# A gated four-layer block on 8 cores: the second expert matrix is sent after the first, and the last tile's expert outputs go to another bank

## The chip, the cores and the metric

The kernel runs on all 8 cores of one Trainium2 chip. Each core has TensorE (PE, matrix products), VectorE (DVE), ScalarE (ACT), GpSimd (POOL) and SyncE (SP, which here only issues transfers). Every core runs the same program on an eighth of the batch, with no traffic between the cores. The metric is device time in microseconds (us) of the slowest core.

## The reference: what is computed

The input is 64 sequences of 64 tokens with 256 features, and a context of 64 features for each token. Four layers follow one another, each a gated residual on a layer norm:

```
x = x + tanh(g_xattn[0]) * L0_xattn(layernorm(x), ctx)     # 32 heads of 8, softmax over 64 keys
x = x + tanh(g_ffn[0])   * L0_ffn(layernorm(x))            # ternary weights, rounded activations
x = x + tanh(g_xattn[1]) * L1_xattn(layernorm(x), ctx)     # 16 heads in a latent space of 64
x = x + tanh(g_ffn[1])   * L1_ffn(layernorm(x))            # 8 experts of 176 units, top 2
```

The change touches the last layer only:

```
scores = xf @ gate_w.T + gate_b + bias
comb   = gates of the two best experts, 0 elsewhere
h      = silu(einsum('td,ehd->teh', xf, w1) + b1)
y      = einsum('teh,edh->ted', h, w2) + b2
out    = einsum('ted,te->td', y, comb)
```

## The kernel before

A core has 8 sequences, that is 512 tokens, held as TILES = 4 tiles of P = 128 tokens in `xs`. All four layers run over these four tiles, and tiles of neighbouring layers overlap. The stages of a layer are small functions `f(t, p)` with t the tile and p = t % 2 the half of a double buffer. For each engine `in_order` takes a hand-written table, a stage with one number for each of its calls, and emits the calls in the order of the numbers. Each engine works through its queue in that order, and waits on semaphores (`wait_ge`) where a stage needs another engine's result.

The products of the last layer are made to full precision from two fp16 parts of each operand, high and low. The expert matrices come from memory as fp32 `w1f` and `w2f` (1408 KB each), into a part of the arena that is free once the weights of the third layer have been multiplied together. SyncE issues both transfers in `expert_weights` (L454 to L461), at the end of its queue and ahead of the four `results`. Both wait for the products of the third layer's weights (m_bh, m_bl) and raise one semaphore, `ld_w1`, by 16 each. ScalarE makes the high parts in `w1_high` (L787, two calls, one per half of the features) and `w2_high` (L792, two calls), VectorE the low ones in `w1_low` (L1853) and `w2_low` (L1859). The first call of `w1_high` waits for `ld_w1` at 32, that is for both matrices, and the other three need no wait of their own.

In ScalarE's order `w1_high` has the numbers 94 and 99, among stages of the third layer. Around its first call stand `l_qevac(1)` (L879) at 89, `l_exps(0)` (L898 and L903) at 90, `l_exps(1)` at 93, then `normalise` (L230) for the last tile at 95, `l_qevac(1)` at 96, `l_tevac` (L871) at 97 and `l_exps(0)` (L898) of the third tile's turn at 98. `w2_high` has 116 and 133.

The last layer on PE, for each tile: `e_hid(c)` makes the hidden units in three chunks c of 4, 4 and 3 blocks of 128 (L1431), `e_combT` transposes the gates into bank 7 (L1413), from where ScalarE copies them out (`e_ctev`, L945, which raises `e_cte`), `e_spread(c)` spreads them over the units (L1453), and `e_outp(c)` multiplies with w2 (L1471 for the bias, L1474 for the blocks, three matmuls each). Between spread and output the units are scaled by VectorE (`e_scale`, L1841), their high parts copied by ScalarE (`e_high`, L969) and their low parts made by GpSimd (`e_low`, L686, which raises `e_hs`, one per chunk). The output of a tile is gathered in `bank[6]`, and VectorE's `e_final` (L1848) adds it to `xs` and raises `e_x`, which releases the result's transfer (L466). `bank` is the eight banks of PSUM, 512 fp32 for each partition.

Since all tiles' outputs use bank 6, `e_outp(0)` of tile t waits for `e_x` of the tile before. On PE the numbers at the end are: `e_spread(1)` of the last tile at 243, `e_outp(2)` of the third tile at 244, `e_spread(2)` of the last at 245, and the three `e_outp` of the last tile at 246, 247 and 248. On VectorE `e_final` of the third tile has 201 and stands between `e_scale(1)` (200) and `e_scale(2)` (202) of the last.

Of the kernel before, what the change touches and what calls it, by code (L numbers as in the profile page):

```python
# [7 lines left out]
ALU = mybir.AluOpType  # L8
# [8 lines left out]
P = 128  # L17
ALL_BATCH, SEQ, D = 64, 64, 256
BATCH = ALL_BATCH // CORES
TILES = BATCH * SEQ // P  # L20
# [32 lines left out]
GATES = 32  # L53
# [26 lines left out]
def build(nc, d, out):  # L80

    with ExitStack() as ctx:
        def sb(name, shape, dt=F32):
            return ctx.enter_context(nc.sbuf_tensor(name, shape, dt))

        def sem(name):
            return ctx.enter_context(nc.semaphore(name))


        xs = sb("xs", [P, TILES, D])  # L90
# [28 lines left out]
        g3s = sb("g3s", [P, 2])  # L119
# [17 lines left out]
        w2T = sb("w2T", [P, 2, EB, D], F16)  # L137
        gw16 = sb("gw16", [P, 2, 2, EXPERTS], F16)
        gb8 = sb("gb8", [P, EXPERTS])
        b2s = sb("b2s", [3 * GATES, 3, D], BF16)  # L140
# [5 lines left out]
        bank = [ctx.enter_context(nc.psum_tensor(f"bank{i}", [P, 512], F32)) for i in range(8)]  # L146
# [71 lines left out]
        def normalise(a, ln, read):  # L218
# [17 lines left out]
        ld_early, ld_tables, ld_late, ld_halves, ld_ctx, ld_kT, ld_kTs, ld_w1, ld_bias = (sem(f"ld_{n}") for n in (  # L236
            "early", "tables", "late", "halves", "ctx", "kT", "kTs", "w1", "bias"))
# [108 lines left out]
        cT16 = m4.take([2, P], BF16)  # L346
        hs = m4.take([2, 2, EB * P], F16)
# [7 lines left out]
        CHUNKS4 = [(0, 4), (4, 8), (8, EB)]  # L355
        HID4 = [3, 4]
        SPREAD4 = [0, 5]

        def diagonal(matrix, part, r):

            return matrix[64 * r:64 * r + 64, :, part, :, 64 * r:64 * r + 64]
# [23 lines left out]
        def _(sp):  # L385
# [68 lines left out]
            def expert_weights(k, p):  # L454

                sp.wait_ge(m_bh, GROUPS)
                sp.wait_ge(m_bl, GROUPS)
                if k == 0:
                    sp.dma_start(w1f, d["w1T"]).then_inc(ld_w1, 16)
                else:  # L460
                    sp.dma_start(w2f, d["w2T"]).then_inc(ld_w1, 16)  # L461

            def results(t, p):
# [16 lines left out]
                (rope_swapped, (19,)),  # L480
                (rope_keys, (21,)),
                (expert_weights, (24, 25)),
                (results, (26, 27, 28, 29)))
            sp.wait_ge(e_out, 16 * TILES)
# [252 lines left out]
        def _(a):  # L737
# [45 lines left out]
            def w1_high(c, p):  # L783

                if c == 0:
                    a.wait_ge(ld_w1, 32)
                a.activation(w1T[:, 0, c], w1f[:, c], ACT.Copy, scale=S_W1).then_inc(w_hi, 1)  # L787

            def w2_high(c, p):

                part = slice(0, 6) if c == 0 else slice(6, EB)
                a.activation(w2T[:, 0, part], w2f[:, part], ACT.Copy, scale=S_W2).then_inc(w_hi, 1)  # L792

            def a_nmax(t, p):
# [167 lines left out]
            def e_high(c):  # L962
# [38 lines left out]
                (l_exps(0), (90, 98, 106, 115)),  # L1001
                (l_exps(1), (93, 101, 110, 117)),
                (w1_high, (94, 99)),
                (l_revac(0), (100, 109, 118, 123)),
                (l_revac(1), (104, 111, 119, 126)),
                (l_chigh(0), (105, 113, 121, 127)),
                (l_chigh(1), (107, 114, 124, 130)),
                (w2_high, (116, 133)),
                (normalise(a, ln4, e_tr), (120, 125, 134, 140)),
                (e_tevac, (122, 128, 139, 145)),  # L1010
# [10 lines left out]
        def _(pe):  # L1021
# [414 lines left out]
            def e_spread(c):  # L1436

                def f(t, p):
# [13 lines left out]
                    for j in range(j0, j1):  # L1452
                        last = pe.matmul(bank[SPREAD4[(p + c) % 2]][:, (j - j0) * P:(j - j0 + 1) * P], sel3[:, j, :], cT16[:, p],  # L1453
                                         start=True, stop=True)
# [3 lines left out]
            def e_outp(c):  # L1458

                def f(t, p):  # L1460
                    j0, j1 = CHUNKS4[c]
                    pe.wait_ge(e_hs, 3 * t + c + 1)
                    if t and c == 0:
                        pe.wait_ge(e_x, t)
                    elif c == 0:
                        pe.wait_ge(w_lo, 4)
                        pe.wait_ge(b2_joined, 2)
                        pe.wait_ge(l_rb, 2 * TILES)
                        pe.wait_ge(l_re, 2 * TILES)
                    if c == 0:  # L1470
                        pe.matmul(bank[6][:, 0:D], cT16[0:3 * GATES, p], b2s[:, 0, :], start=True, stop=False)  # L1471
                    for j in range(j0, j1):
                        for n, (hp, wp) in enumerate(((0, 0), (0, 1), (1, 0))):
                            last = pe.matmul(bank[6][:, 0:D], hs[:, p, hp, j * P:(j + 1) * P], w2T[:, wp, j, :],  # L1474
                                             start=False, stop=(j == EB - 1 and n == 2))
                    last.then_inc(e_y, 1)
                return f
# [59 lines left out]
        def _(v):  # L1537
# [295 lines left out]
            def e_scale(c):  # L1833

                def f(t, p):
                    j0, j1 = CHUNKS4[c]
                    if t >= 2:
                        v.wait_ge(e_hs, 3 * t + c - 5)
                    v.wait_ge(e_sl, 3 * t + c + 1)
                    v.wait_ge(e_cb2, 3 * t + c + 1)  # L1840
                    v.scalar_tensor_tensor(hf[:, p, j0 * P:j1 * P], sh4[:, p, j0 * P:j1 * P], S_H, bank[SPREAD4[(p + c) % 2]][:, 0:(j1 - j0) * P],  # L1841
                                           ALU.mult, ALU.mult).then_inc(e_hf, 1)
                return f

            def e_final(t, p):

                v.wait_ge(e_y, 3 * t + 3)
                v.scalar_tensor_tensor(xs[:, t, :], bank[6][:, 0:D], g3s[:, 1:2], xs[:, t, :], ALU.mult, ALU.add).then_inc(e_x, 1)  # L1848

            def w1_low(c, p):  # L1850

# [3 lines left out]
            def w2_low(c, p):  # L1855
# [68 lines left out]
                (e_scale(1), (185, 190, 196, 200)),  # L1924
                (e_scale(2), (186, 194, 198, 202)),
                (e_final, (193, 197, 201, 203)))


# [117 lines left out]
```

## Time and profile before

| | |
|---|---|
| time, median of 3 runs | 160.31 us (159.57 to 160.64) |
| the profiled execution's own time | 158.96 us |
| its span on core 0, which the page shows | 156.1 us |
| spans of the eight cores | 154.5 to 156.4 us |
| PE / DVE / ACT / POOL busy | 91% / 73% / 73% / 58% |
| granted TensorE clock | 1.000 of full (0.999 on core 1) |

The profile is one execution, recorded by the hardware. The span runs from the first to the last instruction of a core; the time of the run holds in addition what lies around it. A line such as L787 is a line of the kernel's source. "idle before" gives how long an engine stood still ahead of an instruction and whose work ended that wait. A matmul's end is modelled, so that matmuls in a row seem to overlap by about 0.16 us. The program is the same on all cores, and so two cores can be compared row by row.

### The profile page before, as it was taken

Reading aid. Unit: us, or ns where it says so; the run is one execution under the profiler, and the core shown is the slowest. Engines: PE = TensorE matmul, PEld = TensorE weight load, DVE = VectorE, ACT = ScalarE, POOL = GpSimd, SP = SyncE. Lnnn points to the kernel's source line nnn. Section 1 sums busy time; section 2 is a strip of 40 time slices with the busy share of each in tenths; the row PEclk is TensorE's granted clock in tenths of the full one; section 3 lists DMA queues with packets and bytes.
Section 4 is the critical chain, followed back from the end, with each engine's and each line's share of the span. In section 5 each row is a group of like instructions: output and inputs, shape, how many; then the busy total and the mean of one; then the engine's idle time right before and its main releaser. Section 6 shows DMA issues by size and latency. Waiting matters only on the chain.

```text
span 156.1 us, 4446 instructions; the slowest of 8 cores (154.5 to 156.4 us)
## 1 busy us (share of the span) xinstructions
PE 141.5 (91%) x1670; PEld 104.9 (67%) x1670; DVE 113.9 (73%) x274; ACT 113.4 (73%) x218; POOL 90.8 (58%) x167
## 2 busy tenths in 40 slices
PE   2876998989899999999997899999899999999983
PEld 0243636647736757877865667768489999999972
DVE  6597889879479969989784787937877777944331
ACT  3429999998999468774778898876849899546420
POOL 6517360981557696774618365876538478485750
PEclk9999999999999999999999999999999999999999
DMA  4999999994269970000497000000000000010000
GB/s 111 166 271 334 302 245 345 212 411 163 72 176 313 268 253 3 4 0 2 141 278 317 10 4 0 4 0 4 2 4 0 0 6 4 0 40 0 34 34 34
DMA packets 6948, 17.83 MB, mean 114 GB/s; under 512 B 2000, under 2 KB 3536, under 8 KB 6160
## 3 DMA queue, kind: packets, MB, share of 16 engines
q1 hardware_dynamic: 6928, 17.56, 37.7%
q8 instruction: 13, 0.21, 0.6%
q14 instruction: 7, 0.06, 0.1%
HBM read 17.00 MB, written 0.52 MB: 112 GB/s over the span
## 4 chain that ended last, share of the span: by engine, by line
PE 66%; ACT 12%; DVE 8%; DMA 6%; issue 5%; SPq 1%; DVEq 0%; ACTq 0%
PE bank L1431 9%; PE bank L1474 9%; DMA arena<-in_w 6%; PE bank L1259 6%; PE bank L1372 5%; PE bank L1201 4%; PE bank L1064 4%; PE bank L1356 3%; PE bank L1307 3%; PE bank L1046 3%; ACT arena L809 2%; PE bank L1074 2%; ACT wgv L752 2%; PE bank L1202 2%; PE bank L1228 2%
## 5 line engine op out<-in xcount | busy, mean ns | idle before, releaser
L213 POOL TENSOR_TENSOR arena<-arena,half 128x1 f32<-128x1 f32 x16 | 10.8, 673 | 14.5 <-DVE arena L202 14.5
L1431 PE MATMUL bank<-arena,w1T 128*128 128x128 f16 x264 | 16.3, 219 | 0.0
L686 POOL TENSOR_TENSOR arena<-arena 128x512 f16<-128x512 f32 (+1 forms) x12 | 12.6, 1060 | 5.3 <-ACT arena L969 5.3
L1474 PE MATMUL bank<-w2T,arena 128*128 128x256 f16 x132 | 15.5, 272 | 0.0
L1431 PEld LDWEIGHTS bank<-arena,w1T 128*128 128x128 f16 x264 | 15.2, 98 | 0.1
L1032 PE MATMUL bank<-wA 128*128 128x512 f16 x36 | 11.1, 434 | 3.1 <-DVE wA L1540 3.1
L1474 PEld LDWEIGHTS bank<-w2T,arena 128*128 128x128 f16 x132 | 12.7, 98 | 1.4
L1626 DVE TENSOR_REDUCE arena<-bank 128x8 f32<-128x512 f32 x16 | 10.7, 685 | 3.7 <-PE bank L1109 3.7
L1259 PE MATMUL bank<-arena,wA 128*128 128x128 f16 x192 | 12.3, 219 | 0.7 <-DVE arena L1752 0.6
L230 ACT ACTIVATE arena<-xs,arena 128x256 f32<-128x256 f32 x16 | 9.6, 601 | 4.4 <-POOL arena L215 4.2
L694 POOL TENSOR_TENSOR arena<-arena 128x512 f16<-128x512 f32 x8 | 9.6, 1210 | 5.2 <-ACT arena L921 5.2
L957 ACT ACTIVATE arena<-bank,late 128x128 f32<-128x128 f32 x44 | 12.3, 386 | 0.3 <-PE bank L1431 0.3
L1259 PEld LDWEIGHTS bank<-arena,wA 128*128 128x128 f16 x192 | 11.1, 98 | 2.0 <-issue 1.9
L702 POOL TENSOR_TENSOR arena<-arena 128x512 f16<-128x512 f32 x8 | 8.8, 1099 | 6.3 <-ACT arena L903 6.1
L1841 DVE SCALAR_TENSOR_TENSOR arena<-arena,bank 128x512 f32<-128x512 f32 (+1 forms) x12 | 7.3, 639 | 6.3 <-PE bank L1453 6.2
L969 ACT ACTIVATE arena<-arena 128x512 f16<-128x512 f32 (+1 forms) x12 | 7.1, 623 | 6.2 <-DVE arena L1841 6.2
L1372 PE MATMUL bank<-wB,arena 128*128 128x256 f16 x96 | 11.3, 273 | 0.0
L1372 PEld LDWEIGHTS bank<-wB,arena 128*128 128x128 f16 x96 | 9.1, 98 | 1.0
L1201 PE MATMUL bank<-wgv,arena 128*128 128x512 bf16 x32 | 9.5, 380 | 0.0
L809 ACT ACTIVATE arena<-bank 128x512 f32<-128x512 f32 x16 | 8.7, 600 | 0.2 <-PE bank L1133 0.2
L1109 PE MATMUL bank<-arena 128*128 128x256 f16 x32 | 6.0, 274 | 2.6 <-ACT arena L823 1.2
L1032 PEld LDWEIGHTS bank<-wA 128*128 128x128 f16 x36 | 3.7, 109 | 7.0 <-DVE wA L1540 3.0
(206 smaller groups left out, 385.3 us busy)
## 6 DMA issues: line engine op xcount, KB each, us to landing
arena<-in_w SPq DMA_DIRECT2D x3, 1024.0 KB, 11.6
arena<-in_Wq SPq DMA_DIRECT2D x4, 512.0 KB, 9.6
arena<-in_Wo SPq DMA_DIRECT2D x4, 512.0 KB, 11.4
arena<-in_Cq SPq DMA_DIRECT2D x4, 384.0 KB, 9.2
arena<-in_w1T SPq DMA_DIRECT2D x1, 1408.0 KB, 9.6
arena<-in_w2T SPq DMA_DIRECT2D x1, 1408.0 KB, 12.5
halves<-in_halves SPq DMA_DIRECT2D x1, 1280.0 KB, 16.3
arena<-in_Dq SPq DMA_DIRECT2D x4, 192.0 KB, 8.8
```

The costliest lines, as they stand in the source:

```text
L213: g.tensor_tensor(ln.rs[:, p, :], ln.ve[:, p, :], half[:, :], ALU.pow).then_inc(ln.rstd, 1)
L230: a.activation(dst, src, ACT.Identity, scale=ln.rs[:, p, :], bias=ln.sh[:, p, :]).then_inc(ln.xn, 1)
L686: g.tensor_tensor(hs[:, p, 1, part], hf[:, p, part], hs[:, p, 0, part], ALU.subtract).then_inc(e_hs, 1)
L809: a.activation(PT1[:, p, j], bank[4 + j % 2][:, :], ACT.Exp, scale=8.0 ** -0.5 / (S_Q * S_K)).then_inc(a_exp, 1)
L957: last = a.activation(sh4[:, p, j * P:(j + 1) * P], bank[HID4[(p + c) % 2]][:, (j - j0) * P:(j - j0 + 1) * P], ACT.Silu, bias=b1c[:, j:j + ...
L1032: pe.matmul(bank[2][:, :], warm[:, 0:P], warm, start=True, stop=True)
L1201: pe.matmul(dst, xqT[:, p, c, :], wgv[:, c, cols], start=(c == 0), stop=False)
L1259: last = pe.matmul(bank[1][:, k * P:(k + 1) * P], wA[:, wp, c, pair * P:(pair + 1) * P], xT3[:, p, xp, c, :], start=(n == 0), stop=(n == 5))
L1372: last = pe.matmul(bank[7][:, 0:D], cT[:, p, cp, k, :], wB[:, wp, k, :], start=(k == 0 and n == 0), stop=(k == PAIRS1 - 1 and n == 2))
L1431: last = pe.matmul(bank[HID4[(p + c) % 2]][:, (j - j0) * P:(j - j0 + 1) * P], w1T[:, wp, k, j * P:(j + 1) * P], xT4[:, p, xp, k, :], start ...
L1474: last = pe.matmul(bank[6][:, 0:D], hs[:, p, hp, j * P:(j + 1) * P], w2T[:, wp, j, :], start=False, stop=(j == EB - 1 and n == 2))
L1626: v.tensor_reduce(mx1[:, p, gp, 8 * b:8 * b + 8], bank[MAX1[j % 2 if t < 2 else 0]][:, :].rearrange("p (k n) -> p k n", k=8), AX.X, ALU.ma ...
```

## The change

SyncE waits for `ld_w1` at 16 ahead of the transfer of w2, so this is issued when w1 has landed. The first call of `w1_high` waits for 16, and the first call of `w2_high` for 32. A table `OUT4` gives the bank of each tile's expert output: 6 for the first three tiles, 7 for the last. The last tile's `e_outp(0)` therefore waits no longer for the `e_final` of the tile before, but for the last copy of the gates out of bank 7 (`e_cte` at 4). `e_final` reads the same table. No number in any order table is changed, and no instruction is added or removed on any engine.

```diff
--- before.py
+++ after.py
@@ -355,6 +355,7 @@
         CHUNKS4 = [(0, 4), (4, 8), (8, EB)]
         HID4 = [3, 4]
         SPREAD4 = [0, 5]
+        OUT4 = [6, 6, 6, 7]
 
         def diagonal(matrix, part, r):
 
@@ -458,6 +459,7 @@
                 if k == 0:
                     sp.dma_start(w1f, d["w1T"]).then_inc(ld_w1, 16)
                 else:
+                    sp.wait_ge(ld_w1, 16)
                     sp.dma_start(w2f, d["w2T"]).then_inc(ld_w1, 16)
 
             def results(t, p):
@@ -783,12 +785,14 @@
             def w1_high(c, p):
 
                 if c == 0:
+                    a.wait_ge(ld_w1, 16)
+                a.activation(w1T[:, 0, c], w1f[:, c], ACT.Copy, scale=S_W1).then_inc(w_hi, 1)
+
+            def w2_high(c, p):
+
+                part = slice(0, 6) if c == 0 else slice(6, EB)
+                if c == 0:
                     a.wait_ge(ld_w1, 32)
-                a.activation(w1T[:, 0, c], w1f[:, c], ACT.Copy, scale=S_W1).then_inc(w_hi, 1)
-
-            def w2_high(c, p):
-
-                part = slice(0, 6) if c == 0 else slice(6, EB)
                 a.activation(w2T[:, 0, part], w2f[:, part], ACT.Copy, scale=S_W2).then_inc(w_hi, 1)
 
             def a_nmax(t, p):
@@ -1460,18 +1464,20 @@
                 def f(t, p):
                     j0, j1 = CHUNKS4[c]
                     pe.wait_ge(e_hs, 3 * t + c + 1)
-                    if t and c == 0:
+                    if c == 0 and 0 < t < TILES - 1:
                         pe.wait_ge(e_x, t)
+                    elif c == 0 and t:
+                        pe.wait_ge(e_cte, TILES)
                     elif c == 0:
                         pe.wait_ge(w_lo, 4)
                         pe.wait_ge(b2_joined, 2)
                         pe.wait_ge(l_rb, 2 * TILES)
                         pe.wait_ge(l_re, 2 * TILES)
                     if c == 0:
-                        pe.matmul(bank[6][:, 0:D], cT16[0:3 * GATES, p], b2s[:, 0, :], start=True, stop=False)
+                        pe.matmul(bank[OUT4[t]][:, 0:D], cT16[0:3 * GATES, p], b2s[:, 0, :], start=True, stop=False)
                     for j in range(j0, j1):
                         for n, (hp, wp) in enumerate(((0, 0), (0, 1), (1, 0))):
-                            last = pe.matmul(bank[6][:, 0:D], hs[:, p, hp, j * P:(j + 1) * P], w2T[:, wp, j, :],
+                            last = pe.matmul(bank[OUT4[t]][:, 0:D], hs[:, p, hp, j * P:(j + 1) * P], w2T[:, wp, j, :],
                                              start=False, stop=(j == EB - 1 and n == 2))
                     last.then_inc(e_y, 1)
                 return f
@@ -1845,7 +1851,7 @@
             def e_final(t, p):
 
                 v.wait_ge(e_y, 3 * t + 3)
-                v.scalar_tensor_tensor(xs[:, t, :], bank[6][:, 0:D], g3s[:, 1:2], xs[:, t, :], ALU.mult, ALU.add).then_inc(e_x, 1)
+                v.scalar_tensor_tensor(xs[:, t, :], bank[OUT4[t]][:, 0:D], g3s[:, 1:2], xs[:, t, :], ALU.mult, ALU.add).then_inc(e_x, 1)
 
             def w1_low(c, p):
```

## Rows read from the trace of the kernel before

**Rows 1.** the page, part 1, busy time of the engines (core 0).

```profile
PE 141.5 (91%) x1670; PEld 104.9 (67%) x1670; DVE 113.9 (73%) x274; ACT 113.4 (73%) x218; POOL 90.8 (58%) x167
```

**Rows 2.** the cores, span and granted TensorE clock.

```profile
core 0: 156.1 us, clock 1.000
core 1: 154.7 us, clock 0.999
...
core 3: 156.0 us, clock 1.000
core 4: 156.4 us, clock 1.000
```

**Rows 3.** the waits of ScalarE, 80 to 95 us, core 0, then core 3.

```profile
ACT w1T L787 <- DMA arena<-in_w2T: 0.7, 1, 0.7
...
ACT w1T L787 <- DMA arena<-in_w2T: 0.8, 1, 0.8
```

**Rows 4.** the timeline of core 0 at the end: start, length, engine, line.

```profile
148.75 0.33 PE L1453 MATMUL bank<-arena,halves 128*128 128x128 bf16 x3
148.95 0.48 DVE L1848 SCALAR_TENSOR_TENSOR xs<-bank,g3s,xs 128x256 f32<-128x256 f32 x1 [0.20 <-PE bank L1474]
149.49 1.09 POOL L686 TENSOR_TENSOR arena<-arena 128x512 f16<-128x512 f32 x1 [1.04 <-ACT arena L969]
149.49 1.92 POOL L686 TENSOR_TENSOR arena<-arena 128x512 f16<-128x512 f32 x2 [1.04 <-ACT arena L969]
149.58 0.27 PE L1471 MATMUL bank<-b2s,arena 96*128 96x256 bf16 x1 [0.50 <-DVE xs L1848]
149.69 3.77 PE L1474 MATMUL bank<-w2T,arena 128*128 128x256 f16 x33
```

**Rows 5.** the timeline of ScalarE on core 1.

```profile
83.80 0.60 ACT L879 ACTIVATE arena<-bank 128x512 f16<-128x512 f32 x1 [0.63 <-PE bank L1309]
...
88.28 0.59 ACT L898 ACTIVATE arena<-bank 128x512 f32<-128x512 f32 x1
```

**Rows 6.** the timeline of ScalarE on core 0.

```profile
84.60 0.60 ACT L879 ACTIVATE arena<-bank 128x512 f16<-128x512 f32 x1 [0.63 <-PE bank L1309]
...
85.72 0.63 ACT L903 ACTIVATE arena<-arena 128x512 f16<-128x512 f32 x1
...
89.73 0.59 ACT L898 ACTIVATE arena<-bank 128x512 f32<-128x512 f32 x1
...
105.07 1.47 ACT L792 ACTIVATE w2T<-arena 128x1536 f16<-128x1536 f32 x1
```

**Rows 7.** the transfers, KB each, us to landing, core 0, then core 5.

```profile
arena<-in_w1T SPq DMA_DIRECT2D x1, 1408.0 KB, 9.6
arena<-in_w2T SPq DMA_DIRECT2D x1, 1408.0 KB, 12.5
...
arena<-in_w1T SPq DMA_DIRECT2D x1, 1408.0 KB, 6.5
```

**Rows 8.** the timeline of SyncE on core 0.

```profile
74.08 0.33 SPq L459 DMA_DIRECT2D arena<-in_w1T  x1
74.51 0.38 SPq L461 DMA_DIRECT2D arena<-in_w2T  x1
```

**Rows 9.** the chain that ended last, core 0: start, length, what.

```profile
3.04 8.96 DMA arena<-in_w
...
139.47 1.31 PE bank L1474 x12
...
147.71 0.23 PE bank L1453 x4
```

**Rows 10.** the timeline of core 4: SyncE, PE, ScalarE.

```profile
74.36 0.33 SPq L459 DMA_DIRECT2D arena<-in_w1T  x1
...
84.17 0.34 PE L1259 MATMUL bank<-arena,wA 128*128 128x128 f16 x3 [0.49 <-issue]
...
85.56 0.60 ACT L879 ACTIVATE arena<-bank 128x512 f16<-128x512 f32 x1 [0.63 <-PE bank L1309]
```

More of the change, by code:

```diff
@@ L785, in w1_high @@
                 if c == 0:
-                    a.wait_ge(ld_w1, 32)
+                    a.wait_ge(ld_w1, 16)
                 a.activation(w1T[:, 0, c], w1f[:, c], ACT.Copy, scale=S_W1).then_inc(w_hi, 1)
@@ L791, in w2_high @@
                 part = slice(0, 6) if c == 0 else slice(6, EB)
+                if c == 0:
+                    a.wait_ge(ld_w1, 32)
                 a.activation(w2T[:, 0, part], w2f[:, part], ACT.Copy, scale=S_W2).then_inc(w_hi, 1)
```

## The prediction

> **What bounds the kernel now.** I read the page first. PE is busy 91% of the span of core 0 [rows 1], so a wait anywhere else counts only where PE runs dry behind it, and in 156 us there are few such places. Next comes the list of spans by core [rows 2]: the eight cores run the same program and differ by 1.9 us. The reader is to see the order: core 1 is early, cores 0 and 3 late, core 4 last. The run's time is that of the slowest, so each edit has to be worked out for the cores that are late.
>
> The change names two waits of the trace. The first is ScalarE's, ahead of the first conversion of w1T (L787). The view of waits on core 0 shows it idle for 0.7 us there, and the releaser is the transfer of w2T, which that instruction doesn't read [rows 3]. Core 3 lost 0.8 us in the same way [rows 3]; over all cores it is four of eight (0, 2, 3 and 7, with 0.4 to 0.8 us). The second is PE's, near the end: the last tile's output product (L1471) waits for VectorE's L1848 on the tile before, since both use bank 6 [rows 4].
>
> **Is the first wait on the path?** ScalarE's queue is in order. Behind L787 stand the normalisation of the last tile (L230), then the exponential L898, on which PE's weighted sums depend. The eight cores are a ready experiment, since core 1 did not wait. From the start of L879 to the start of the L898 behind it, core 1 takes 88.28 - 83.80 = 4.48 us [rows 5] and core 0 takes 89.73 - 84.60 = 5.13 us [rows 6]. The difference is 0.65 us, of a wait of 0.70. From that L898 to the end of the span it is 154.7 - 88.28 = 66.42 us on core 1 and 156.1 - 89.73 = 66.37 us on core 0 [rows 2, 5, 6]. So nothing later takes the loss back: the wait is on the path for all but 0.05 us. For core 3 the same sum gives some 0.8 - 0.05 = 0.75 us.
>
> **First edit, the head.** SyncE now sends w2T when w1T has landed, and L787 asks for w1T alone.
> - When does w1T land? On core 0 they were issued 0.43 us apart, and took 9.6 and 12.5 us [rows 7, 8]; core 5 had w1T in 6.5 [rows 7]. The latest that I can justify is that w1T gains nothing from being alone: 74.08 + 9.6 = 83.7 us. The earliest is a proportional share: the two landed together within 12.5 + 0.43 = 12.9 us of the first issue, so half the bytes take about 6.5 us, 80.6 us (an estimate from those rows). ScalarE is ready when L903 has ended, at 85.72 + 0.63 = 86.35 us [rows 6]. Even the late end is 2.6 us early. The wait goes whole: -0.65 us on core 0, -0.75 on core 3, and L787 starts at about 86.3 us.
> - When does w2T land? At the late bound it is issued at 83.7 + about 0.4, and takes 9.6 as w1T did: 93.7 us. Taking the slower time, 12.5, twice still gives 74.08 + 25 = 99.1 us. Its first reader, the conversion at L792, starts at 105.07 [rows 6]. At least 6 us cover it, 11 at the value I take; without cover each us of lateness would cost a us.
> - SyncE is held by the added wait for 6.5 to 9.6 us. Behind it in its queue stand only the four result transfers, and the first of them is issued long after 105 us, so this costs nothing.
>
> The Trainium skill, "DMA: Bandwidth & Descriptors", section "Anatomy of one DMA", puts a transfer at about 2.0 us fixed plus its bytes at 436 GB/s and lays most of the fixed part to completion, so two in a row pay it twice. By that figure w2T would land about 2 us later than before, near 89 us (an estimate by the page), and the trace's 105.07 leaves that harmless.
>
> **Second edit, the tail.** On core 0 [rows 4] PE's last three matmuls of L1453 start at 148.75, and at the rate of four in 0.23 us [rows 9] they free PE by about 148.92. VectorE's L1848 runs 148.95 to 149.43, and L1471 starts at 149.58: 0.66 us after PE was free. Bank 7 takes this dependence away. The new wait on e_cte is met already, because the spread L1453 of this tile waits for the same copy.
>
> But 0.66 us isn't what comes out, since something else is late next. The 12 matmuls of the first chunk take 1.31 us [rows 9], plus 0.11 for L1471. Started at 148.92 they end at 150.34. The second chunk needs GpSimd's L686, which starts at 149.49 and takes 1.09: ready at 150.58 [rows 4]. No row shows a handoff from GpSimd to PE, so its price has bounds: the nearest row is VectorE to PE, 149.58 - 149.43 = 0.15 us; the ends are 0 and 0.4. With 0.15 the second chunk starts at 150.73. Before, it started at 149.69 + 1.31 = 151.00. So the gain is **0.27 us**, between 0.02 (handoff of 0.4) and 0.42 (handoff of 0). The third chunk is ready at 149.49 + 1.92 = 151.41 [rows 4], and PE comes to it at 150.73 + 1.31 = 152.04, so nothing more is lost. The rest of the saving turns into a wait of PE for GpSimd of about 0.4 us. Where VectorE's L1848 of the tile before stands makes no difference now; L1841 behind it keeps its place.
>
> **The sum on the profiled execution** (158.96 us, so 2.86 us lie around the span of core 0). Core 0: 156.1 - 0.65 - 0.27 = 155.2. Core 3: 156.0 - 0.75 - 0.27 = 155.0. Core 4 is the case to look at. It did not wait for w2T, because PE had been late before: a gap of 0.49 us marked as issue in the middle of L1259, and from the issue of w1T (74.36) to L879 it took 11.20 us, against 84.60 - 74.08 = 10.52 on core 0 [rows 6, 8, 10]. That stall of 0.68 us filled the time that w2T would have cost. If it comes again at the same place, core 4 gains only the tail, 156.4 - 0.27 = 156.1. If it doesn't, core 4 would end at 74.36 + 10.52 + 4.48 + 66.4 - 0.27 = 155.5. One core in eight had such a gap there, so the likeliest is that the last core has none: from 156.4 to 155.5, **-0.9 us**, which is what core 0 gives too (0.92).
>
> The three runs have their median at 160.31, 1.35 above the profiled execution. I take the same difference off it: 160.31 - 0.9 = **159.4 us**. About 1% (1.6 us) is what a measurement of this kernel can tell from no change, so I forecast "same", with a small gain beneath it.
>
> **Rivals.**
> - *The last core has a stall that hides the head's gain.* As core 4, above: only the tail counts, 160.31 - 0.27 = 160.0. For it: core 4 is the one with the widest span. Against: seven of eight cores don't show it. The same time comes out if the change doesn't do what it says at the head, w1T landing no earlier than w2T did; against that, w1T took 2.9 us less than w2T on core 0 [rows 7], and less on every other core too.
> - *The head gives more.* The runs without the profiler took 1.35 us longer. If all of that is slower transfers, the wait for w2T was longer there by up to as much, and the change gives up to 0.9 + 1.35 = 2.25 us, 158.1; with half of it, 158.7. For: half of the cores wait on that transfer. Against: the start of the kernel also hangs on transfers (the chain of core 0 begins with 9 us of one [rows 9]), and slower ones there move every core alike, with no gain.
> - *Slower: the longer stretch of transfers brings more stalls of PE.* w1T and w2T now occupy the queues up to 89 to 94 us instead of 87, beside 6 us more of PE's work between L1259 and L1372. If gaps like core 4's (0.68 us each) are made by that traffic, a late core may get one more: 156.4 - 0.27 + 0.68 = 156.8, which is +0.4 and 160.7. It decides from the point where the added stalls on the last core exceed what head and tail give, 0.27 us on a core like 4 and 0.92 on one like 0. For: core 4's gap lies inside the transfers' time. Against: the same bytes move, only spread out, and seven cores pass them without a gap.
>
> The view of core 4 shows the gap at 83.68 inside the transfers [rows 10]; its cause isn't shown. The Trainium skill, "Runtime: NRT & Kernel Launch", section "Instruction fetch mechanics", says that an engine's next block of instructions is fetched by DMA while it runs and that this is mostly hidden. By that rule no stall comes, and the head counts in full (-0.9); by core 4's row, taken as the rule, only the tail would (-0.27). Seven cores side with the first.
>
> **How the numbers follow.** Forecast 159.4: 0.60. Stall or no head gain, 160.0: 0.21. More at the head, 158.1 to 158.9: 0.13. Slower, 160.7 or above: 0.06. The range of 158.4 to 160.6 takes in the first two with the spread of a median of three (0.5 to 0.7 us to either side of 160.31), and leaves out the far half of the third and most of the fourth. Under 158.7 (over 1% faster): 0.13. Over 161.9: 0.03. The rest, 0.84, within 1%.
>
> **What would show it.** Right: no core has L787 waiting for a transfer; the stretch from L879 to L898 is 4.5 us on all cores; w1T lands in 6 to 9.6 us and w2T before 94 us; from L898 to the end it is 66.1 us instead of 66.4; PE waits about 0.4 us for L686 ahead of the second chunk of the last tile, and not for L1848. Wrong: L787 still starts late (then w1T is the limit); the tail shortens by over 0.5 us (the handoff or the first chunk's start was misread); a gap marked as issue on PE after 87 us on several cores (the third rival).

## The result, and the profile after

The changed kernel takes 158.97 us (median of 22 runs) against 160.62 us for the kernel before (22 runs beside it). The ratio is 0.9912, with a 95% interval of 0.9889 to 0.9935. Medians here are of all runs, while a ratio compares fast runs alone and leaves out those in which one die was late at a lower clock, or which took over 1.5% longer than the fastest of their kernel; so it isn't the quotient of the medians. Taken off the 160.31 us of the runs shown before, it is 1.4 us faster (1.0 to 1.8), 158.9 us. The forecast was 159.4 us with 0.9 us of gain: right in sign and inside its range, but smaller than what was measured, just under the lower end of the interval.

The profiled execution of the changed kernel is one in which cores 4 and 7 were late long before the change acts (w1T issued at 75.55 and 77.40 us, TensorE's mean clock at 0.989 of full), so its own span says little. What can be compared is the length of stretches, on cores at full clock such as core 2. The list of spans:

```profile
core 2: 155.5 us, clock 1.000
...
core 4: 156.7 us, clock 0.989
...
core 7: 158.4 us, clock 0.989
```

The timeline of ScalarE on core 2, which answers to [rows 6]:

```profile
84.97 0.60 ACT L883 ACTIVATE arena<-bank 128x512 f16<-128x512 f32 x1 [0.63 <-PE bank L1313]
...
86.08 0.63 ACT L907 ACTIVATE arena<-arena 128x512 f16<-128x512 f32 x1
86.62 1.36 ACT L789 ACTIVATE w1T<-arena 128x1408 f16<-128x1408 f32 x1
...
89.44 0.59 ACT L902 ACTIVATE arena<-bank 128x512 f32<-128x512 f32 x1
```

No core has L789 waiting for a transfer any more; on core 2 it starts at 86.62 us, when L907 has let it go. From L883 to the L902 behind the conversion it is 89.44 - 84.97 = 4.47 us, and 4.47 or 4.48 on all eight cores. Before, it was 4.48 on core 1 and 5.13 on core 0 [rows 5, 6]. The head did what the sum said.

The transfers on core 2, their landing times and their issues, beside [rows 7, 8], and then the first reader of w2T:

```profile
arena<-in_w1T SPq DMA_DIRECT2D x1, 1408.0 KB, 8.5
arena<-in_w2T SPq DMA_DIRECT2D x1, 1408.0 KB, 8.2
```

```profile
74.44 0.33 SPq L460 DMA_DIRECT2D arena<-in_w1T  x1
83.06 0.33 SPq L463 DMA_DIRECT2D arena<-in_w2T  x1
```

```profile
104.77 1.47 ACT L796 ACTIVATE w2T<-arena 128x1536 f16<-128x1536 f32 x1
```

w1T took 8.5 us though it was alone, and 7.0 to 8.9 us over the eight cores, against 6.5 to 9.6 when both were sent together. Over all profiles of this document but f4_heavy's it is 5.8 to 9.6 us on 56 cores alone (median 7.5), and 5.7 to 10.1 on 48 cores together (median 8.1). w2T landed at 83.06 + 8.2 = 91.3 us, 13 us ahead of L796.

The end of core 2, which answers to [rows 4]. GpSimd's row for one chunk comes from a narrower window:

```profile
148.44 0.33 PE L1457 MATMUL bank<-arena,halves 128*128 128x128 bf16 x3
...
148.61 0.27 PE L1477 MATMUL bank<-b2s,arena 96*128 96x256 bf16 x1
...
148.65 0.48 DVE L1854 SCALAR_TENSOR_TENSOR xs<-bank,g3s,xs 128x256 f32<-128x256 f32 x1 [0.20 <-PE bank L1480]
...
150.34 2.19 PEld L1480 LDWEIGHTS bank<-w2T,arena 128*128 128x128 f16 x21 [0.42 <-POOL arena L688]
```

```profile
149.19 1.09 POOL L688 TENSOR_TENSOR arena<-arena 128x512 f16<-128x512 f32 x1 [1.04 <-ACT arena L973]
```

L1477 now starts at 148.61, before VectorE's L1854 of the tile before it (148.65), so the wait on bank 6 is gone. Twelve weight loads later PE's loads stand still for 0.42 us, until L688 ends at 149.19 + 1.09 = 150.28; the load starts at 150.34. That is the handoff of which no row of before told the price: 0.06 us to the load. From L902 to the end it is 155.5 - 89.44 = 66.06 us, against 66.37 on core 0 before [rows 2, 6]. The tail is worth 0.31 us here. Core by core it is 0.3 to 0.4 on cores 2 to 5 and 7, and 0.2 on core 6. Cores 0 and 1 took 66.7 and 66.6 us, more than before: on both the granted clock was 0.94 between 120 and 130 us.

So the rows give 0.65 to 0.75 us at the head on a core that waited, and 0.3 to 0.4 at the end: 1.0 to 1.1 us. But core 4 of before had no wait to lose, and cores like it should have held the gain at 0.3. The run gained more. The experiments look for what took care of them.

### The profile page after: what moved, and what is told of

The parts are those of the page before. It is cut to its first block, busy times and chain, and to the rows that moved or that the text cites. A ratio compares the mean times of both kernels' runs of the same rounds, so it can differ in the third digit from the quotient of the medians.

```text
span 158.4 us, 4446 instructions; the slowest of 8 cores (154.5 to 158.4 us)
## 1 busy us (share of the span) xinstructions
PE 143.2 (90%) x1670; PEld 105.5 (67%) x1670; DVE 113.9 (72%) x274; ACT 113.4 (72%) x218; POOL 90.6 (57%) x167
## 4 chain that ended last, share of the span: by engine, by line
PE 58%; DMA 12%; DVE 8%; ACT 7%; SPq 7%; issue 4%; POOL 2%; DVEq 0%; POOLq 0%
PE bank L1435 9%; PE bank L1480 8%; DMA arena<-in_w 6%; DMA arena<-in_Wo 6%; PE bank L1263 6%; PE bank L1376 5%; PE bank L1068 4%; PE bank L1311 3%; PE bank L1360 3%; SPq L453 3%; PE bank L1205 2%; PE bank L1232 2%; PE bank L1113 2%; PE bank L1457 1%; PE bank L1036 1%
## 5 line engine op out<-in xcount | busy, mean ns | idle before, releaser
L1480 PE MATMUL bank<-w2T,arena 128*128 128x256 f16 x132 | 15.7, 272 | 0.1
L688 POOL TENSOR_TENSOR arena<-arena 128x512 f16<-128x512 f32 (+1 forms) x12 | 12.6, 1058 | 5.3 <-ACT arena L973 5.3
L1036 PE MATMUL bank<-wA 128*128 128x512 f16 x36 | 12.7, 487 | 3.1 <-DVE wA L1546 3.1
L1480 PEld LDWEIGHTS bank<-w2T,arena 128*128 128x128 f16 x132 | 12.7, 98 | 1.8 <-POOL arena L688 0.4
L1113 PE MATMUL bank<-arena 128*128 128x256 f16 x32 | 6.5, 291 | 2.9 <-ACT arena L827 2.2
```

Source lines behind the costliest of these rows:

```text
L688: g.tensor_tensor(hs[:, p, 1, part], hf[:, p, part], hs[:, p, 0, part], ALU.subtract).then_inc(e_hs, 1)
L1036: pe.matmul(bank[2][:, :], warm[:, 0:P], warm, start=True, stop=True)
L1113: last = pe.matmul(bank[MAX1[j % 2 if t < 2 else 0]][:, h * 4 * SEQ:(h + 1) * 4 * SEQ], qM[:, p, b, h, 2 * gp:2 * gp + 2, :].rearrange("p ...
L1480: last = pe.matmul(bank[OUT4[t]][:, 0:D], hs[:, p, hp, j * P:(j + 1) * P], w2T[:, wp, j, :], start=False, stop=(j == EB - 1 and n == 2))
```

## The experiments

Each ratio is to the kernel before, run on the same chip; kernels named together ran on one chip.

**The head alone** (e1_head). Edit, against the changed kernel:

```diff
-        OUT4 = [6, 6, 6, 7]
+        OUT4 = [6, 6, 6, 6]
...
-                    if c == 0 and 0 < t < TILES - 1:
+                    if t and c == 0:
                         pe.wait_ge(e_x, t)
-                    elif c == 0 and t:
-                        pe.wait_ge(e_cte, TILES)
```

> Only the head of the change: w2T is sent when w1T has landed, each conversion waits for its own matrix; the last tile's output stays in bank 6. Theory A (the two waits are all there is, priced as in the profile of before: 0.65 to 0.75 us at the head on a core that waited, 0.33 at the tail as the profile after shows): the stretch from L883 to L902 is 4.47 us on every core, from that L902 to the end 66.4 us, and the time is 0.6 us (0.4%) under before, ratio about 0.996. Theory B (the head gives more in most executions than in the profiled one, since the wait for w2T is longer there): the same rows, but 1.0 to 1.2 us (0.7%), ratio about 0.993. Theory C (the gain beyond 0.9 us is no property of the change): ratio within 0.996 and 1.000.

Measured: 159.53 us, ratio 0.9960 (0.9920 to 1.0001). The stretch to L902 is 4.47 or 4.48 us on all cores, and from there to the end 66.3 to 66.5. PE waits for VectorE again, on core 3:

```profile
150.80 0.27 PE L1475 MATMUL bank<-b2s,arena 96*128 96x256 bf16 x1 [0.50 <-DVE xs L1852]
```

The rows are as theories A and B both have them. The ratio is A's, but the interval takes in B's 0.993 and the range of C, so it does not tell them apart. Note that this kernel also sends one matrix after the other: whatever that is worth is contained in these 0.6 us (0.0 to 1.3).

**The tail alone** (e2_tail, same chip):

```diff
-                    sp.wait_ge(ld_w1, 16)
                     sp.dma_start(w2f, d["w2T"]).then_inc(ld_w1, 16)
...
                 if c == 0:
-                    a.wait_ge(ld_w1, 16)
+                    a.wait_ge(ld_w1, 32)
```

> Only the tail of the change: the last tile's output in bank 7; both matrices are sent together and the first conversion waits for both. Theory A and theory B both expect 66.05 us from L898 to the end on every core (before: 66.4), and a time 0.33 us (0.2%) under before, ratio 0.998; cores that are late at w1T still wait 0.4 to 0.8 us for w2T. If the tail carries the surprise, the ratio is 0.995 or lower.

Measured: 161.47 us as the median of 12 runs, above the 160.29 of before beside it; the ratio is 0.9960 (0.9912 to 1.0009), but it rests on 5 of the 12 runs. So the times show neither the expected 0.998 nor a surprise in the tail. From L901 to the end it is 66.0 to 66.3 us. Three cores wait for w2T as before, core 1 like this:

```profile
87.47 1.38 ACT L788 ACTIVATE w1T<-arena 128x1408 f16<-128x1408 f32 x1 [0.74 <-DMA arena<-in_w2T]
```

Core 7 of the same profile does not wait, and is later than any of them. Its SyncE, PE and ScalarE:

```profile
74.71 0.33 SPq L460 DMA_DIRECT2D arena<-in_w1T  x1
...
82.66 1.37 PE L1262 MATMUL bank<-arena,wA 128*128 128x128 f16 x21 [0.26 <-DVE arena L1757]
85.42 0.34 PE L1262 MATMUL bank<-arena,wA 128*128 128x128 f16 x3 [1.40 <-issue]
...
86.81 0.60 ACT L882 ACTIVATE arena<-bank 128x512 f16<-128x512 f32 x1 [0.63 <-PE bank L1312]
```

From the issue of w1T to L882 core 7 takes 86.81 - 74.71 = 12.10 us; undisturbed it is 10.53, as on core 0 before (84.60 - 74.08 = 10.52) [rows 6, 8]. The gap of 1.40 us stands at the same instruction as the one of 0.49 on core 4 before [rows 10]: ahead of the last 3 of 24 matmuls. On this core the gap hides the wait for w2T and costs more than it (1.57 us, where cores 1 to 3 waited 0.38 to 0.74).

**Each conversion waits for its own matrix, but both are sent at once** (e3_split, same chip). The two ways of saving the wait are parted here:

```diff
-                    sp.wait_ge(ld_w1, 16)
-                    sp.dma_start(w2f, d["w2T"]).then_inc(ld_w1, 16)
+                    sp.dma_start(w2f, d["w2T"]).then_inc(ld_early, 16)
...
-                    a.wait_ge(ld_w1, 32)
+                    a.wait_ge(ld_early, 32)
```

(ld_early stood at 16 long before, from the transfer of `early`.)

> The whole change, but w2T is sent together with w1T as before and counts on a semaphore of its own, so that the first conversion waits for w1T alone. It tells the wait that is removed from the transfers being sent one after the other. If only the wait counts (theories A and B): w1T lands 6.5 to 9.6 us after its issue, ahead of ScalarE's need, and the time equals that of the whole change within 0.3 us (ratio to before 0.991 to 0.994). If sending the second later matters by itself (the rival D: less traffic while PE's instructions are fetched and fewer gaps marked issue, or w1T too late when it shares the queues): 0.5 us or more slower than the whole change, ratio 0.995 or above, with L790 waiting for w1T or a gap of PE on some cores.

Measured: 160.23 us, ratio 0.9985 (0.9936 to 1.0034). No core waits for a matrix and the tail is 66.0 to 66.1 us on all, so both waits are gone, and still little of the gain is there (the interval just reaches the 0.994 of theories A and B). Cores 1 and 7 have the gap; core 7, with its transfer of w1T:

```profile
84.82 0.34 PE L1262 MATMUL bank<-arena,wA 128*128 128x128 f16 x3 [1.04 <-issue]
```

```profile
arena<-in_w1T SPq DMA_DIRECT2D x1, 1408.0 KB, 9.9
```

That is the rival D of the expectation. It had to be shown again and tested for its cause. The slowest core of this profile isn't one of the two, though: core 5 (159.9 us) has no gap here and was late before, w1T being issued at 78.89 us. PE's weight loads had stood still for 2.27 us ahead of L1067 at 31.06; in the windows that follow, the granted clock is 0.50 of full, the lower of its two levels (1.2 and 2.4 GHz), from 33 to 38 us, and 1.00 again from 39.

**Whole change and split kernel, side by side, twice** (f1_whole with f2_split, then h1_whole with h2_split on another chip; no new edit).

> The whole change again, beside the next kernel on one chip. Finding so far: in the kernels that send both matrices at once (before, tail alone, split) 7 of 24 cores take 0.1 to 1.6 us longer from the issue of w1T to the L879 row ahead of the first conversion (nominal 10.53 us), each time by a gap marked issue on PE ahead of the last 3 of 24 matmuls of L1259; in the kernels that send one after the other 3 of 24 do, by 0.1 to 0.4. Theory E (sending one after the other is itself worth time, since a block of PE's instructions is fetched at that point and stands behind less data): at most 2 of 8 cores over 10.53 here, none by more than 0.5 us; ratio to before 0.990 to 0.993. Theory A (only the removed waits count): the ratio is 0.994 to 0.996, and equal to that of the next kernel.

> The split kernel again: no wait for w2T, bank 7, but both matrices sent at once. Theory E: 2 or 3 of 8 cores with a gap on PE of 0.3 us or more at the same instruction, and a time 0.4 to 0.8 us above that of the whole change on the same chip. Theory A: the same time as the whole change within 0.3 us.

> The whole change once more, beside the split kernel, since the intervals of the first pair overlapped. So far 10 of 40 cores have the gap on PE near 83 us where both matrices are sent at once, 2 of 48 where one follows the other. Theory E: ratio to before 0.990 to 0.993, at most 1 of 8 cores with the gap. Theory A: 0.994 to 0.996.

> The split kernel once more. Theory E: 0.4 to 0.8 us above the whole change, ratio 0.995 to 0.998, 1 to 3 of 8 cores with the gap. Theory A: the same as the whole change.

| | whole change | both sent at once |
|---|---|---|
| first pair | 158.88 us, 0.9933 (0.9887 to 0.9978) | 159.39 us, 0.9968 (0.9928 to 1.0009) |
| second pair | 158.61 us, 0.9912 (0.9874 to 0.9950) | 158.95 us, 0.9961 (0.9922 to 1.0001) |
| earlier | 0.9912 (0.9889 to 0.9935) | 0.9985 (0.9936 to 1.0034) |

By their expectations f2 and h2 came out as theory E has it (two cores and one with the gap, ratios of about 0.997 and 0.996), and so did h1; f1's ratio of 0.9933 lies between E and A. Within each pair the intervals overlap, and the third row isn't a pair (after and e3_split, on different chips). Weighted by the widths of their intervals the three on the left give 0.9915 and the three on the right 0.9970, a difference of 0.0054, with 0.0031 to either side: 0.9 us, between 0.4 and 1.4. The two pairs alone give 0.0044, with 0.0041 to either side: 0.7 us, between 0.05 and 1.4. The difference is there, just, and its size is rough.

The spans that each run lists for its eight cores show the difference without a profile. Take the cores whose mean clock was 0.995 or more. Their median is 155.2 us with either kernel, but spans of 156.5 us or more are 13 of 310 with the whole change and 35 of 249 with both sent at once (6 of 167 against 26 of 165 in the two pairs). The late cores are what changes, not the usual one.

The profiles say where. Counting cores with a gap marked issue at this one point of PE, of 0.1 us or more: where both matrices are sent at once 11 of 48 cores have one, from 0.17 to 1.40 us (before, e2, e3, f2, f3 and h2). Where one follows the other it is 3 of 56, from 0.22 to 0.49 us (after, e1, e4, f1, g1, g2 and h1). The expectation of f1 counts any delay of over 0.1 us from the issue of w1T to L883, and so has a few more. The largest of the latter, core 4 of g1_swap:

```profile
84.54 0.34 PE L1263 MATMUL bank<-arena,wA 128*128 128x128 f16 x3 [0.49 <-issue]
```

On that core w1T took 9.6 us and landed at 84.35; the matmuls behind the gap start at 84.54. This holds more widely, and tells most of the cores that are hit from the others. Where both are sent at once, w1T took 9.1 us or more on 11 of the 48 cores, and 9 of them have the gap; where one follows the other it did on 2 of 56, and both have it. On those 11 cores PE goes on between 0.04 us before and 0.45 us after w1T has landed. The other three (core 7 of e2_tail, core 2 of f2_split, core 4 of h1_whole) had w1T in 5.7 to 8.9 us, and PE went on while w2T was under way. So w1T is seldom that late when it is sent alone, and the gap is as seldom; what holds up w1T itself is not shown.

Nor is the gap the only thing that makes a core the last. In 4 of the 6 profiles with both sent at once the slowest core has it. In the 7 with one after the other the slowest never has it: it is each time the core on which w1T was issued last. Taking the excess over 10.53 us off every core makes the slowest core of the six profiles earlier by 0.3 us on average, and by 1.0 at most (an estimate from the rows). That is at the low end of what the times give.

**Is it a place in PE's instructions?** (f3_shift, on the chip of the first pair.) To the split kernel:

```diff
                 pe.matmul(bank[2][:, :], warm[:, 0:P], warm, start=True, stop=True)
+                if n == 35:
+                    for _ in range(4):
+                        pe.matmul(bank[2][:, 0:8], warm[:, 0:P], warm[:, 0:8], start=True, stop=True)
```

> The split kernel with four small matmuls of 8 columns (8 instructions of PE) added behind the last warming matmul, near 38 us. If the gap belongs to a place in PE's stream of instructions (a block that is fetched), it stands 8 instructions earlier in the program: ahead of the last 7 of the 24 matmuls of that product, not the last 3, on the cores that have one (1 to 3 of 8). If it belongs to the product or to what it waits for, it stays ahead of the last 3.

Measured: 159.42 us, ratio 0.9971 (0.9923 to 1.0020). Three cores have the gap, 0.17, 0.72 and 1.27 us, and all three have it ahead of the last 7 matmuls. Core 4, timeline of PE:

```profile
82.24 1.14 PE L1265 MATMUL bank<-arena,wA 128*128 128x128 f16 x17 [0.25 <-DVE arena L1760]
84.64 0.58 PE L1265 MATMUL bank<-arena,wA 128*128 128x128 f16 x7 [1.27 <-issue]
```

Before: 21 and 3. Now: 17 and 7. The four added matmuls with their four weight loads ran at 23.5 us (not near 38, as the expectation has it), 60 us earlier, and the gap moved by exactly these. What waits is not the product and no semaphore that the profile shows; it hangs on the place in PE's stream of instructions.

The page also counts the instruction queue's packets (packets, MB, share). This is a core of the change (the same on all cores of every kernel here but one), and then core 4 of f3_shift:

```profile
q8 instruction: 13, 0.21, 0.6%
```

```profile
q8 instruction: 14, 0.23, 0.6%
```

Eight instructions more on PE, and this queue has one packet more, on all eight cores. The packets have 0.21 MB / 13, or 16 KB each, and PE's 1670 matmuls and 1670 weight loads [rows 1] make 257 for each of the 13. So these packets carry PE's instructions, and a wait for one of them is the reading that fits the gap. Core 5 of e4_swap has two such gaps in a row, and the windows view counts what lies between them (PE's matmuls, then the weight loads, in brackets behind their busy time):

```profile
84.08 0.34 PE L1263 MATMUL bank<-arena,wA 128*128 128x128 f16 x3 [0.22 <-issue]
...
92.75 1.54 PE L1263 MATMUL bank<-arena,wA 128*128 128x128 f16 x24 [0.22 <-issue]
```

```profile
83.90:92.70 8.80, 7.12 (x122) 4.74 (x122) 6.18 (x10) 7.53 (x13) 4.52 (x6) 1.00 0.44 166
```

122 matmuls and 122 weight loads, 244 instructions, beside PE's few others. The Trainium skill, "Runtime: NRT & Kernel Launch", section "Instruction fetch mechanics", has an engine's instructions fetched in blocks of 16 KiB, or 256 instructions, by a DMA queue while the engine runs, and mostly hidden. Packet size and distance agree with that. "Mostly hidden" holds at this point for 37 of 48 cores or 53 of 56, but not for the slowest core in 4 of the 6 profiles with both sent at once, and it is the slowest that counts.

**More data in the queues** (f4_heavy, same chip as f1 to f3). To the split kernel:

```diff
                     sp.dma_start(w2f, d["w2T"]).then_inc(ld_early, 16)
+                    sp.wait_ge(f_gp, 2 * TILES)
+                    sp.wait_ge(f_vp, 2 * TILES)
+                    sp.dma_start(wgv[:, :, :].rearrange("p a b -> p (a b)").bitcast(F32), d["w0"][0]).then_inc(ld_tables, 16)
...
                     a.wait_ge(ld_early, 32)
+                    a.wait_ge(ld_tables, 32)
```

> The split kernel with a third transfer of 1024 KB issued right behind the two (into the first layer's gate weights, which nothing reads any more at that point). The output is unchanged. If data in the queues delays PE's fetch, more or longer gaps: 3 or more of 8 cores over 10.53 us from w1T's issue to L882, also at the next such point some 8 us later (PE near 92 us), and a time 0.5 us or more above the split kernel. If the gaps have nothing to do with the amount of data queued, they stay at 2 of 8 and only near 83 us.

Measured: 159.78 us, ratio 0.9964 (0.9914 to 1.0013), so not slower than the split kernel (0.9968) by anything that can be told: that part of the expectation missed. The third transfer was issued 0.9 us behind w1T. The gap is on four of eight cores, of 1.04, 1.31, 1.40 and 1.67 us, all longer than 1 us; no second gap near 92 us. On all four w1T had landed in 8.1 to 8.5 us, and PE went on 2.1 to 2.9 us later, with the other two transfers still under way. The longest, core 6:

```profile
82.88 1.37 PE L1266 MATMUL bank<-arena,wA 128*128 128x128 f16 x21 [0.26 <-DVE arena L1761]
85.92 0.34 PE L1266 MATMUL bank<-arena,wA 128*128 128x128 f16 x3 [1.67 <-issue]
```

Four of 8 against 11 of 48 points the way of theory E, but eight cores are too few to show that more data makes more gaps.

**A better end** (e4_swap on the chip of e1 to e3, and again as g1_swap). In PE's table:

```diff
-                (e_spread(1), (212, 222, 234, 243)),
+                (e_spread(1), (212, 222, 234, 242)),
...
-                (e_outp(1), (226, 235, 242, 247)),
+                (e_outp(1), (226, 235, 243, 247)),
```

> The whole change, and one order more: on PE the spread of the last tile's second chunk (number 243) changes places with the second chunk of the third tile's output product (242), so that scaling, high and low parts of that chunk come 1.3 us earlier. After the change PE waits 0.42 us for GpSimd's L688 ahead of the second chunk of the last tile. If that wait is what is left of the 0.66 us at the tail, it goes: from L902 to the end 65.7 us instead of 66.05, and the time is 0.3 to 0.4 us under that of the whole change (1.7 us under before, ratio 0.989). If another chunk or VectorE's order is late next, the stretch stays within 0.1 us of 66.05.

> The whole change with the spread of the last tile's second chunk one place earlier on PE, again, beside the next kernel on one chip. Expected: no core of 8 with a gap of 0.3 us or more on PE near 83 us, 65.7 us from L902 to the end, ratio to before 0.989 to 0.993 (the change as priced, and 0.35 us).

Measured: 158.86 us, ratio 0.9923 (0.9883 to 0.9962), and then 158.10 us (6 runs), ratio 0.9882 (0.9841 to 0.9922). PE on core 2 of e4_swap:

```profile
145.62 0.39 PE L1457 MATMUL bank<-arena,halves 128*128 128x128 bf16 x4
145.84 2.46 PE L1480 MATMUL bank<-w2T,arena 128*128 128x256 f16 x21
148.13 0.33 PE L1457 MATMUL bank<-arena,halves 128*128 128x128 bf16 x3
148.30 0.27 PE L1477 MATMUL bank<-b2s,arena 96*128 96x256 bf16 x1
148.41 3.77 PE L1480 MATMUL bank<-w2T,arena 128*128 128x256 f16 x33
```

The spread (4 matmuls of L1457) stands ahead of 21 matmuls of L1480 instead of 9, and the last 33 run with no wait, their last ending at 152.18. From L902 to the end it is 65.7 or 65.8 us on 15 of the 16 cores, 0.35 us under the whole change, as expected; the 16th, core 5 of e4_swap, has the second gap and takes 66.1. The time of e4_swap is no better than that of the whole change (0.9933 and 0.9912), and g1_swap has the lowest ratio of all, a little under its expectation; the intervals overlap, so a gain in time isn't shown. One core of g1_swap had a gap of 0.49 us, where the expectation had none of 0.3 or more.

**The same idea on an earlier transfer** (g2_gate, beside g1_swap; it failed):

```diff
+                sp.wait_ge(m_ldw[1], 48)
                 sp.dma_start(halves[:, :], d["halves"]).then_inc(ld_halves, 16)
```

> The same kernel, and the same idea used once more: SyncE waits until the second group of head weights has landed before it sends halves (1280 KB, first needed near 42.9 us). In the profiles so far 6 of 80 cores have a gap of 1.3 to 2.3 us marked issue on PE ahead of the small products of L1067/L1068 near 29 us, while transfers are queued, and these are among the last cores of their runs. If the gap comes from data that stands ahead of PE's instructions, it appears on fewer cores or not at all, the issue of w1T comes at 73 to 74.5 us on all cores instead of up to 78, and the time is 0.5 to 1.5 us under the kernel beside it (ratio to before 0.982 to 0.990). If halves comes too late, PE waits for it at L1183 (43 us) and the kernel is slower by that wait. If the data ahead of the fetch is the second group itself, nothing changes.

Measured: 159.09 us, ratio 0.9944 (0.9907 to 0.9981), against 0.9882 beside it. The expectation had 0.982 to 0.990, so it missed. halves was issued at 33.7 to 37.5 us and took 5.4 to 8.7 us, and on two cores PE waited for it at L1183 (0.68 us on core 1, 0.29 on core 5), which is the second case of the expectation. The gaps at this point of the kernel stayed, on core 3 at both products (weight loads of PE):

```profile
25.18 0.30 PEld L1031 LDWEIGHTS bank<-wabs,ones_sum 128*128 128x128 f32 x2 [1.56 <-issue]
...
30.83 1.86 PEld L1069 LDWEIGHTS bank<-arena 128*128 128x128 f32 x16 [1.62 <-issue]
```

Both stand before halves was issued, so it can't have caused them, and holding it back did not remove them. That is the third case of the expectation; that the earlier weights themselves are what stands in the way there wasn't tried.

## Why the prediction was right, and where it was not

- *The head's wait* was placed and priced rightly. It was -0.65 on core 0 and -0.75 on core 3, by comparison with core 1, and after the change every core shows core 1's 4.48 us.
- *When w2T lands*: between 87.9 and 92.0 us, inside the bounds; L796 was never held up. Half of the bytes did not take half of the time: w1T alone took 7.0 to 8.9 us, not the 6.5 of the proportional estimate. The Trainium skill, "DMA: Bandwidth & Descriptors", section "Anatomy of one DMA — SWDGE (gpsimd) path", has a sum, fitted to transfers that GpSimd issues, by which one of this size would land in about 2.0 + 3.3 = 5.3 us (an estimate by the page). Here SyncE issues them, on eight cores at once, and they took longer on every core (5.7 us or more).
- *The tail* was 0.27 us and came out at 0.3 to 0.4. The term that was off is the handoff from GpSimd to PE, taken from VectorE's row as 0.15 us to the matmul. Measured alike, to the start of the weight load, VectorE's is 0.12 us on core 0 before (the load of L1471 at 149.55) and GpSimd's 0.06; with this 0.06 us less the sum gives 0.33. What is late next was named rightly (L688, 0.42 us).
- *The step that failed* is the third rival, with the sentence behind it on core 4: the prediction took the stall of PE as a thing that the change leaves alone or makes more frequent, because the transfers last longer. The runs showed the opposite: with one sent after the other 3 of 56 cores have it against 11 of 48, and the longest is 0.49 us against 1.40. The effect of the change on the stall was set at zero for the forecast. The kernels with and without serial sending put it at 0.9 us (0.4 to 1.4), the two pairs alone at 0.7 (0.05 to 1.4). That this and the 0.5 us of the split kernel add up to the 1.4 is no second proof, since it is the same three ratios taken apart; and e1_head, which has the serial sending and the head's wait removed, gained only 0.6 us (0.0 to 1.3). So the direction is shown, by the gaps and by the list of spans, and the size isn't.
- *"The last core has a stall that hides the head's gain"* is what the split kernel does: both waits are gone, and it gains 0.5 us (ratio 0.9970) rather than 1.0. The case was real, and the forecast stood because the serial sending keeps it mostly away, which is a reason that the prediction didn't have; to that extent it was luck. *"The head gives more"* had a size nearer to the measured one, but its reason, that the wait for w2T is longer in most runs than in the profiled one, is shown by nothing: in the profiles of before and of e2_tail no core waited over 0.8 us.
- The expectation that a late core has no stall, because one core in eight has one, was weak: the slowest of eight cores is slow for a cause, and a stall is one. Another is an early delay with a lower clock: in 27 of 46 executions of the whole change, and in 22 of 36 of the split kernel, the slowest core is one whose mean clock was under 0.995. In the profiles every core at 0.989 or less had w1T issued at 75.2 us or later (up to 78.9), so it was late before anything that the change touches.

Still open is what makes w1T late on some cores, and why a few are hit though w1T is in time. On core 7 of e2_tail w2T landed at 87.8 us and on core 2 at 86.8, both after PE's point near 84, and only core 7 had the gap. Cores 0 and 7 of before had w1T after 9.6 and 9.5 us and no gap. Which of the 16 DMA engines carried the instructions, and what stood ahead of them there, was not tried.

## What to carry to other kernels

A wait that ends on a transfer which the instruction doesn't read is worth removing, and its price is read off from the cores that happen not to wait, stretch by stretch. Two large transfers that are sent at once can also hold up the engines' instructions, as they did here: when the second isn't needed for some 20 us, it is worth trying to send it when the first has landed. And when the metric is the slowest core, look at what makes a core the slowest before assuming that a rare stall is rare there.

## What the runs showed of the hardware that was not expected

- PE stopped for 0.17 to 1.67 us in the middle of a run of equal matmuls, with no semaphore that the profile shows. The place moved with the count of instructions ahead of it (from 21 + 3 to 17 + 7 when eight were added), those eight made the instruction queue's packets 14 instead of 13, and on one core it came twice in a row, 244 matmuls and weight loads apart.
- In 11 of the 14 gaps at this point (f4_heavy's four aside) PE went on within 0.45 us of the landing of w1T, a transfer issued some 10 us earlier that PE didn't wait for.
- GpSimd's result was taken up by PE's weight load 0.06 us after GpSimd's instruction had ended (VectorE's after 0.12 us).
- A transfer of 1408 KB took 5.8 to 9.6 us alone (median 7.5), and 5.7 to 10.1 us with another of its size sent 0.43 us later (median 8.1). The median hardly moved, but 9.1 us or more came on 2 of 56 cores alone and on 11 of 48 with the other behind it.
- On core 5 of e3_split PE's loads stood still for 2.27 us near 30 us; the granted clock was 0.50 of full from 33 to 38 us, with PE busy throughout, and full again from 39.
